# Seven products for eight in the second layers of two experts, and another order of loads in setup

### What is the reference?

```python
mod = (_silu(c) @ wmod).reshape(8, 6, 1, -1)
h = _layernorm(x) * (1 + ca) + sa
x = x + ga * attention(h, W_qkv, b_qkv, ln_w, ln_b)
h = _layernorm(x) * (1 + cb) + sb
# the four experts, on every token (x is h here):
e0 = (silu(x @ sw_w1) * (x @ sw_w3)) @ sw_w2
eq = x @ me_eq_w + me_eq_b
sym = (eq @ me_wv + me_bv) @ me_wo + me_bo
e1 = gelu(sym @ me_c1w + me_c1b) @ me_c2w + me_c2b
syn = x @ ce_syn_w + ce_syn_b
attn = (syn @ ce_wv + ce_bv) @ ce_wo + ce_bo
h2 = _layernorm(syn + attn, ce_n1g, ce_n1b)
h2 = _layernorm(h2 + relu(h2 @ ce_f1w + ce_f1b) @ ce_f2w + ce_f2b, ce_n2g, ce_n2b)
e2 = h2 @ ce_gen_w + ce_gen_b
e3 = gelu(x @ ml_w1 + ml_b1) @ ml_w2 + ml_b2
# top 2 of 4 by router, softmax of the two, weighted sum
```

### Which lines change?

In quarters 1 to 3, c2 and both halves of ml2 are computed with seven products for eight: the hidden layer is taken as 2x2 blocks (token half by parity of its 16 chunks), the weights too (parity of the chunk by parity of the output), and each block product is 8 matmuls. VectorE forms four sums of the hidden layer (in three pieces, two of them during the first layer) and adds two products for each pair of outputs; ScalarE copies three partial products out of PSUM. The fourth product of a pair is issued after the first products of the next. The last step of both layer norms moves from VectorE to ScalarE. In quarter 0 these stages stay plain, but their slots are split: they take 8 units, VectorE forms T1 to T4 a pair ahead, and they are stored. The weights are laid out anew for it. In setup qT is loaded before kT, kT comes in four pieces with a wait for each, and mwo is loaded after eqT.

```diff
@@ -78,7 +79,8 @@
 SLOTS = {"wmod": 24, "qT": 4, "cwo": 4, "eqT": 4, "c1": 8, "wv": 4, "w1": 16, "w3": 16,
          "w2": 16, "c2": 8, "f1": 8, "f2": 8, "gen": 4, "ml1": 16, "ml2": 16}
 FUSED = {"m0": 4, "m1": 8, "m2": 4}
-SPLIT = {"w1": 16, "w3": 16, "m2": 4, "m1": 8, "ml1": 16}
+SPLIT = {"w1": 16, "w3": 16, "m2": 4, "m1": 8, "c2": 8, "ml1": 16,
+         "ml2": 16}
...
+        def usum(q, i, j, n=1):
+
+            if i == 0:
+                return hA[:, j:j + n, :]
+            if i == 2:
+                return u[:, 2 * j:2 * (j + n):2, half(1)]
+            pair = (q, q + 2)[j // 4] % 3
+            flat = (kflat, vflat)[i // 2]
+            return flat[:, pair * 2048:(pair + 1) * 2048].rearrange(
+                "p (kc t) -> p kc t", t=512)[:, j % 4:j % 4 + n]
+
...
             a = attention(0)
-            whole_weight("kT")
-            product("m0", kT, "qT", range(2), a, 8)
+            product("m0", kT, "qT", range(2), a, 8, lhs_wait=key_columns)
...
             product("m2", f1t, "cwo", range(1, 2), a, 7, synL)
-            ahead("mwo")
             whole_weight("mwv")
             a = attention(1)
             product("e1t", mwv, "eqT", range(2), a, 13)
+            ahead("mwo")
...
                     for fc in range(8):
-                        w = weights((q, nm, part * 8 + fc), 128)
+                        if nm == "w2":
...
+                        else:
+                            if fc % 2 == 0:
+                                slots = [(q, nm, part * 8 + fc + s) for s in range(2)]
+                                for slot in slots:
+                                    weights(slot, 256)
+
+                            def tile(k, slots=(slots if nm != "w2" else None)):
+                                o = k // 2 % 4 * 128
+                                return wunit(slots[k // 8], 2 * (k % 2) + fc % 2)[:, o:o + 128]
                         for n in range(2):
                             key = (q, nm, part, fc, n)
...
+                def split_out(nm, part, hid):
+
...
+                        slots = [(q, nm, part * 8 + 2 * i + s) for s in range(2)]
...
+
+                        def seven(name, p, block, moving, start, ready=lambda j: None,
+                                  slots=slots, key=key):
+                            for j in range(8):
+                                ready(j)
+                                w = wunit(slots[j // 4], block)
+                                m = t.matmul(p[:], w[:, j % 4 * 128:(j % 4 + 1) * 128], moving(j),
+                                             start=start and j == 0, stop=j == 7,
+                                             skip_group_check=True)
+                            m.then_inc(S["mm"], C.sig("mm", key + (name,)))
+
...
+                        def hidden(j, i=i):
+                            if i == 0 and j in (0, 4, 7):
+                                c = {0: 6, 4: 12, 7: 14}[j]
+                                t.wait_ge(S["act"], C.at("act", (q, hid, part, c, 0)))
+
+                        def summed(x, i=i):
+                            def ready(j):
+                                if i == 0 and j in (0, 4, 6):
+                                    t.wait_ge(S["dve"], C.at("dve", (q, nm, part, "sums", x,
+                                                                     (j + 2) // 4)))
+                            return ready
+
...
+                        def fifth():
+                            claim(2, key + ("v",))
+                            frees[2] = "dve", key + ("C12",)
+                            seven("P5", pv, T1, sums(0), True, summed(0))
+
+                        def second():
+                            t.wait_ge(S["act"], C.at("act", key + ("p1",)))
+                            if i == 0:
+                                t.wait_ge(S["act"], C.at("act", (q, hid, part, 15, 0)))
+                            seven("P2", pw, B21, chunk(1, 0), False)
+
+                        seven("P1", pz, B11, chunk(0, 0), True, hidden)
+                        if i == 0:
+                            finish_late()
+                            second()
+                            fifth()
+                        else:
+                            fifth()
+                            finish_late()
+                        t.wait_ge(S["act"], C.at("act", key + ("p1",)))
+                        seven("P6", pz, T2, sums(1), False, summed(1))
+                        if i:
+                            second()
+                        t.wait_ge(S["act"], C.at("act", key + ("p5",)))
+                        seven("P3", pv, B22, sums(3), False, summed(3))
+                        t.wait_ge(S["act"], C.at("act", key + ("u2",)))
+                        seven("P7", pz, T3, sums(2), False, summed(2))
+
+                        def last(seven=seven, pz=pz, key=key, slots=slots, chunk=chunk):
+                            t.wait_ge(S["dve"], C.at("dve", key + ("C22",)))
+                            seven("P4", pz, T4, chunk(1, 1), False)
+                            for slot in slots:
+                                release(slot)
+
+                        late.append(last)
...
-                out_stage("c2", 0, ("act", "m1"))
-
-
-                t.wait_ge(S["dve"], C.at("dve", (q, "n1", "out", 7, 1)))
+                if q:
+                    split_out("c2", 0, "m1")
+                else:
+                    out_stage("c2", 0, ("act", "m1"))
...
+                def split_out(nm, part, norm=None, gain=None, bias=None):
+
+                    for i in range(4):
+                        key = (q, nm, part, i)
+                        if i:
+                            s.wait_ge(S["dve"], C.at("dve", (q, nm, part, 2 * i - 1, 0)))
+                        copied(key, "p1", "P1", "z", P[bank_of[key + ("w",)]][:])
+                        if i == 0:
+                            evac_waiting()
+                        free_to_hold(2 * (i % 2))
+                        copied(key, "p5", "P5", "v", held(2 * (i % 2)))
+                        read_by[2 * (i % 2)] = (q, nm, part, 2 * i, 1)
+                        if i == 3 and norm:
+                            for fc in NORMED_AT[3]:
+                                affine(norm, fc, gain, bias)
+                        free_to_hold(2 * (i % 2) + 1)
+                        copied(key, "u2", "P6", "z", held(2 * (i % 2) + 1))
+                        read_by[2 * (i % 2) + 1] = (q, nm, part, 2 * i, 0)
+                        if i == 0 and norm:
+                            for n in range(2):
+                                rstd_of((q, norm, n), n)
+                        if 0 < i < 3 and norm:
+                            for fc in NORMED_AT[i]:
+                                affine(norm, fc, gain, bias)
...
+                def sums_of_hidden(nm, part, hid, x):
...
+                    v.wait_ge(S["act"], C.at("act", (q, hid, part, 2 * (j + n) - 1, 1)))
+                    a11, a21 = [u[:, 2 * j:2 * (j + n):2, half(m)] for m in range(2)]
+                    a12, a22 = [u[:, 2 * j + 1:2 * (j + n):2, half(m)] for m in range(2)]
+                    s1, s2, s3, s4 = [usum(q, m, j, n) for m in range(4)]
+                    key = (q, nm, part, "sums")
+                    v.tensor_tensor(s1, a21, a22, ALU.add).then_inc(S["dve"], sig(key + (0, x)))
+                    done(key + (0, x))
+                    v.tensor_tensor(s2, s1, a11, ALU.subtract).then_inc(
+                        S["dve"], sig(key + (1, x)))
+                    done(key + (1, x))
+                    v.tensor_tensor(s4, a12, s2, ALU.subtract).then_inc(
+                        S["dve"], sig(key + (3, x)))
+                    v.tensor_tensor(s3, a11, a21, ALU.subtract).then_inc(
+                        S["dve"], sig(key + (2, x)))
+
+                def split_out(nm, part, hid, e, bias, norm=None, g=None, b=None):
+
+                    sums_of_hidden(nm, part, hid, 2)
+                    for i in range(4):
+                        key = (q, nm, part, i)
+                        h = 2 * (i % 2)
+                        if norm and i:
+                            for fc in NORMED_AT[i]:
+                                normalise(norm, fc)
+                        gate_pending()
+                        v.wait_ge(S["mm"], C.at("mm", key + ("P2",)))
+                        gate((q, nm, part, 2 * i + 1, 0), e, bias, P[bank_of[key + ("w",)]][:])
+                        added(key, "C12", "P3", "v", "u2", held(h + 1))
+                        added(key, "C22", "P7", "z", "p5", held(h))
+                        done(key + ("C22",))
+                        gate((q, nm, part, 2 * i, 0), e, bias, held(h + 1))
+                        gate((q, nm, part, 2 * i, 1), e, bias, held(h))
+
+                        def last(key=key, i=i):
+                            v.wait_ge(S["mm"], C.at("mm", key + ("P4",)))
+                            gate((q, nm, part, 2 * i + 1, 1), e, bias,
```

(129 more changed lines are left out.)

116 lines of the change are left out of this document (92 added, 24 removed).

### What did one profiled run look like?

How to read it: one execution, slowest core, us unless ns; L and a number is a source line. 1 busy time by engine, 2 the same in 40 slices (tenths; PEclk the granted TensorE clock), 3 DMA queues, 4 the chain that set the end, 5 groups by cost and what they waited for, 6 DMA issues and landing times.

```text
span 4008.6 us, 57102 instructions; the slowest of 8 cores (3987.7 to 4008.6 us)
## 1 busy us (share of the span) xinstructions
PE 3809.9 (95%) x19093; PEld 1749.2 (44%) x19093; DVE 1776.4 (44%) x3337; ACT 1502.2 (37%) x2444; POOL 314.7 (8%) x598
## 2 busy tenths in 40 slices
PE   4959989899999999999999999999999999999999
PEld 2425434344444444444444444444444444444444
DVE  1223536565337345454326345554326344433263
ACT  2334534346241254536231354536231352252412
POOL 1000000001000000000000000000000000000000
PEclk8979999999999999999999999999999999999999
DMA  9774967667555854444434654444424564444344
GB/s 181 139 147 96 221 150 179 160 146 208 87 124 103 217 172 131 135 137 132 85 91 86 189 175 126 143 137 131 85 85 103 159 189 118 125 120 84 95 94 112
DMA packets 129976, 541.01 MB, mean 135 GB/s; under 512 B 12953, under 2 KB 21533, under 8 KB 127006
## 3 DMA queue, kind: packets, MB, share of 16 engines
q0 software_dynamic: 85536, 389.59, 43.7%
q1 hardware_dynamic: 41280, 138.95, 9.9%
q10 hardware_dynamic: 2878, 8.81, 0.7%
HBM read 633.25 MB, written 105.38 MB: 184 GB/s over the span
## 4 chain that ended last, share of the span: by engine, by line
PE 89%; DMA 6%; DVE 2%; issue 2%; ACT 1%; POOL 0%; DVEq 0%; SPq 0%; ACTq 0%; POOLq 0%
PE p L635 33%; PE p L699 27%; PE p L351 14%; PE p L773 6%; PE p L481 5%; PE p L361 1%; DMA wring<-w 1%; PE p L360 1%; DMA wring<-wv 1%; PE p L435 1%; DMA wring<-qT 1%; DMA wring<-eqT 1%; DMA ml_split<-wring 0%; DMA wring<-wmod 0%; DMA wring<-cwo 0%
## 5 line engine op out<-in xcount | busy, mean ns | idle before, releaser
L699 PE MATMUL p<-u,wring 128*128 128x512 bf16 x5120 | 1118.0, 379 | 0.0
L635 PE MATMUL p<-hbuf,wring 128*128 128x512 bf16 x3840 | 962.1, 380 | 7.2 <-DMA wring<-ml 5.9
L635 PE MATMUL p<-hs,wring 128*128 128x512 bf16 x2880 | 739.7, 380 | 28.8 <-ACT p L1022 16.1
L699 PEld LDWEIGHTS p<-u,wring 128*128 128x128 bf16 x5120 | 500.4, 98 | 603.8
L635 PEld LDWEIGHTS p<-hbuf,wring 128*128 128x128 bf16 x3840 | 375.0, 98 | 458.8 <-issue 12.5
L1022 ACT ACTIVATE p<-p 128x512 f32<-128x512 f32 x240 | 139.9, 583 | 823.1 <-PE p L635 813.7
L635 PEld LDWEIGHTS p<-hs,wring 128*128 128x128 bf16 x2880 | 277.4, 98 | 377.8 <-issue 58.2
L1437 DVE TENSOR_TENSOR hA<-p,hA 128x512 f32<-128x512 f32 x224 | 154.8, 691 | 422.9 <-PE p L635 422.9
L351 PE MATMUL p<-xz,wring 128*128 128x512 bf16 x1536 | 332.8, 379 | 0.0
L1383 DVE SCALAR_TENSOR_TENSOR acc<-gtmp,dcols,acc 128x512 f32<-128x512 f32 x384 | 283.2, 743 | 0.0
L1401 DVE TENSOR_TENSOR gtmp<-p,grow 128x512 f32<-128x512 f32 x192 | 132.7, 691 | 291.8 <-PE p L699 291.6
(11 more groups left out here) (188 smaller groups left out, 3370.4 us busy)
## 6 DMA issues: line engine op xcount, KB each, us to landing
wring<-w_split POOLq DMA_DIRECT2D x96, 896.0 KB, 5.2
wring<-w POOLq DMA_DIRECT2D x96, 512.0 KB, 7.7
wring<-ml_split POOLq DMA_DIRECT2D x48, 896.0 KB, 4.9
wring<-ml POOLq DMA_DIRECT2D x80, 512.0 KB, 7.6
wring<-f POOLq DMA_DIRECT2D x64, 512.0 KB, 5.0
wring<-m_split POOLq DMA_DIRECT2D x36, 896.0 KB, 4.8
w_split<-wring SPq DMA_DIRECT2D x32, 896.0 KB, 5.4
wring<-m_sc POOLq DMA_DIRECT2D x44, 512.0 KB, 5.4
```

The source lines that it names most:

```text
L635: m = t.matmul(p[:], w[:, k * 128:(k + 1) * 128], moving[:, k, :], start=start and k == 0, stop=k == 3, skip_group_check=True)
L699: m = t.matmul(p[:], w[:, k, :], u[:, k, half(n)], start=k == 0, stop=k == 15)
```

### How long did it take before?

| what | value |
|---|---|
| three timed runs | 4010.25, 4520.93, 4745.8 us (median 4520.93) |
| profiled execution, own time | 4010.11 us |
| its span, slowest core (all cores) | 4008.6 us (3987.7 to 4008.6) |
| granted TensorE clock, by core | 0.983 to 0.986 |
| TensorE matmul busy | 3809.9 us, 95% |
| VectorE busy | 1776.4 us, 44% |
| ScalarE busy | 1502.2 us, 37% |
| GpSimd busy | 314.7 us, 8% |
| chain that ended last | TensorE 89%, DMA 6%, VectorE 2%, issue 2%, ScalarE 1% |

### What was predicted before the run?

TensorE, busy 95% of the span, was taken to bound the kernel. Gains of 62 and 31 us less losses of 14, 5 and 3 make 71 us off 4010 us: 3939 us, range 3908 to 3978.

### Faster or slower?

Faster: a run takes 0.77% less time than it did.

The changed kernel takes 3982.4 us (median of all four runs: 3975.03, 3982.21, 3982.59 and 4232.36). The ratio to the kernel before (4010.25 and 4011.51 us against the first three) is 0.9923, with a 95% interval of 0.9894 to 0.9952: about 30 us, 0.8% faster. Forecast were 71 us. In some runs of either kernel the cores of one die are granted a lower clock (0.92 in the run of 4232.36 us, 0.98 on the other die) and the time is far longer, as in the runs of 4520.93 and 4745.8 us before; such runs are in no ratio.

What follows compares the result with a forecast made beforehand.

Steps and rivals of the forecast that it cites:

- the pace of the new products: Second layers, quarters 1 to 3: seven-product form keeps four matmuls every 0.86 us, so nothing is lost per matmul.
- the cost of the wide slots: Quarter 0 second layers: eight ring units instead of four stall TensorE 4 to 6 us a stage, about 14 us.
- a wait in quarter 0 that the forecast put at nothing: Quarter 0: no term for a wait for h2; only slot stalls were counted, about 14 us in all.
- a term of the wrong sign in setup: Setup: earlier TensorE start after qT, mostly given back at later waits for the same queue's loads; counted as 3 us gained.
- waits at the starts of stages: Quarters 1 to 3: VectorE nearly full, but each wait has another product before it; 5 us lost for nine starts.
- 28 us for loading mwo behind eqT: Setup: eqT put ahead of mwo can land before it is needed, mwo during eqT's product; 28 us gained.
- 62 less 5 for the starts and 3 for the tail: Nine stages, quarters 1 to 3: 288 fewer matmuls save 62 us; nine starts lose 5 us, a longer tail 3 us.
- the longer tail: Tail: a product now waits for an add; 3 us lost.
- The way to a slower kernel that was named: VectorE's chain delays 36 groups by 3.5 us, quarter 0 stalls double: 126 + 14 us lost, about 4080 us; slower-by-over-2% chance 0.04.

### Why was the prediction wrong?

The forecast was 3939 us, 71 us below the kernel before; 30 us were gained. The direction, the pace of the new products and the cost of the wide slots were right. Three steps failed, which by the stages fell short by about 40 us: a wait in quarter 0 that the forecast put at nothing, a term of the wrong sign in setup, and waits at the starts of stages that were looked for in the wrong place. Each was taken away in a run of its own or on top of another. The time of the kernel alone hardly separates one such run from the changed kernel, as the intervals are 9 to 12 us either way; the stage that each edit touches does.

**Main cause: loads queued behind new stores, a wait of 18 us.** The forecast gave quarter 0 a loss of 14 us, for slots that take eight units instead of four and come later. That term was right: 3.0 and 4.5 us in the first two such stages and 5.3 us in the third once the loads are moved, 12.8 us in all. The way was right too: on core 5 TensorE waited 6.9 us, in four waits, for banks that VectorE's gates had yet to free, and in the third stage VectorE waited 21.6 us for weights to land. What was missed is SyncE's queue. It runs in program order, and the change put the stores of the last eight split slots ahead of the loads of h2 (the input of the experts) for quarter 1. The last of those stores waits for VectorE's last weight combination, 40 us into the stage; the loads left at 1377.0 us, and TensorE, ready at 1369.4 us, stood until 1387.5 us. The stage, the second half of the last second layer, took 79.6 us for 56.9 before. With the loads put ahead of the last six stores, it took 62.2 us, and the kernel 3970.2 instead of 3982.4 us.

**Setup brought 17 us and not 31.** The forecast counted 28 us for loading mwo behind eqT and 3 us for the earlier start with kT in four pieces. The first term was slightly short: with kT loaded whole as before the change, setup ended at 410.4 us instead of 441.7, 31.3 us earlier. The second has the wrong sign. Each piece was issued only once the one before had landed, and the loads behind them left later, those of wmod by 37 us and that of cwv by 46; core 5 moved 78 GB/s in 25 to 50 us, and 173 with kT in one load. TensorE started 11 us earlier, then waited longer for wmod, and setup ended at 424.9 us: a loss of 14.5 us in place of a gain of 3. With kT in one load behind two slots of qT, as in the change, it ended at 408.0 us, so it is the pieces, not their place. Why GpSimd stands still between them is not shown. The Trainium skill, "DMA: Bandwidth & Descriptors", section "SWDGE vs HWDGE vs iDMA", says that for a load issued from GpSimd software computes the descriptors and appends them to rings in SBUF that the DMA engines drain. A ring too full for the next piece's rows would look like this; no run here reads a ring's fill.

**The seven products brought 43 us, where 62 less 5 for the starts and 3 for the tail had been forecast.** The count of 288 matmuls at 0.216 us was right, and six stages of nine went from 55.3 to 48.6 to 48.8 us, 40 us in all. The forecast took each new stage to be worth 6.9 us and allowed 5 us for waits at the starts of all nine. At those starts TensorE hardly waits (48.6 us is 0.2 us above 224 matmuls at full pace). What it missed is what the stage hands on: in the last stage of quarters 1 and 2, VectorE's sums of h2 for the next quarter moved from the middle of the stage to behind its last gates. The next quarter's second product waited 5.2 us for them and ran on at half clock (granted clock 0.50). Those two stages stayed at 57.2 and 56.6 us (56.9 before). With the sums and the router's products moved earlier, besides the loads of h2 ahead of the stores, they took 51.9 and 51.7 us and the kernel 13 us less than with the loads moved alone, 3956.78 us. In quarter 3 the stage gained 3.4 us, 3.3 less than the six; 3 us had been forecast for the longer tail. There the last product waits 0.94 us for an add (core 5), and what follows the last product takes 6.7 us and not 5.3.

**The way to a slower kernel that was named, a VectorE that holds up every group, did not come.** c2 with its norm took 48.6 to 48.8 us at the median, 224 matmuls at 0.216 us being 48.4.

With all three taken away, the kernel took 3944.29 us, a ratio of 0.9842 (0.9825 to 0.9858) to before: 63 us, where the forecast had 71. So the sum of its terms was nearly that of a kernel without these three faults, and its fault was to price the new products and not the three queues around them. The 8 us left over are not traced.

### What carries over to other kernels?

When a change adds work to a queue that runs in order (stores on SyncE, gates on VectorE, loads on GpSimd), follow what stands behind it in that queue and when that is needed next, in the next stage too, not only whether the engine has time to spare. Cutting one load into pieces by columns makes its rows short (4144 more packets under 2 KB here) and can hold up the whole queue; compare when the loads behind it are issued, not only when the first matmul starts. A saving on the engine that bounds the kernel reaches the end only where no wait takes its place: compare stage by stage, since six stages with the full gain and one with a loss look, in the total, like a small gain everywhere.

### What did the runs show of the hardware?

Four loads of kT by a quarter of its columns, 512 KB each, were not in flight together: they were issued at 3.26, 25.82, 33.15 and 39.95 us, and the first three landed at 25.45, 32.85 and 39.64 us (core 5; core 0 shows the same order of issue and landing). Six loads of 512 KB each, two of qT and four of wmod, did go out between 40.8 and 44.0 us while the fourth piece was in flight. With kT as one load of 2048 KB, seven more loads were issued behind it by 7.5 us. Reading the moving operand from one tensor, or from three others besides, did not change the pace of the matmuls, 0.216 us each. After a wait of 5.2 us the granted clock stood at 0.50, and four matmuls took 1.86 us and not 1.03.
